# A vision tower on one core: the second attention's preparation, from a stage of its own to sets of four tiles inside the two attentions

## The chip, the cores and the metric

One core of a Trainium2 chip runs the whole program in one launch. The metric is the device time in microseconds (us), lower is better. The engines are TensorE (PE; its weight loads are PEld), VectorE (DVE), ScalarE (ACT), GpSimd (POOL) and the DMA queue of SyncE (SP). Each runs its own instructions in the order in which they are written; they are coupled by semaphores alone.

## The reference, cut to what matters

```
h = tok(x)                                     # 2 images, 64x64 tokens of 64 channels
h = concat([cls, h])                           # 4097 tokens per image
h = h + attention1(layernorm(h))               # q k^T over all keys, softmax, times x
h = h + ffn0(layernorm(h))                     # below
h = h + ssm(layernorm(h)); h = h + moe(layernorm(h))

ffn0(x):  g = rmsnorm(x, ln1_w)                # so rmsnorm of a layernorm
          q, k, v = g @ wq.T, g @ wk.T, g @ wv.T   # 4 query heads, 2 key/value heads of 16
          q, k = rotate(q), rotate(k)          # 8 angles, cos and sin by position
          y = causal_softmax(q k^T / 4) v      # the second attention
          x = x + y @ wo.T;  then 8 experts on rmsnorm(x)
```

## The kernel before

The tokens stand as 66 tiles of 128 (33 per image, `NT`), a token per partition. The **first attention** works through 18 groups of 456 queries (`AGT`, index `gi`, nine per image) with eight segments each (`SEG`, index `s_`). In a segment PE makes two pairs of score tiles (line 2087), up to three units of maxima for the next group (L2096) and the products with the values (L2106); ACT takes the exponentials (L2247) and DVE the maxima (L2404). PSUM bank 7 serves, in turn, the transposes of shifted queries (L2119, in segments 4 and 7) and those of finished output (L2129, in segment 1), which DVE adds to `H`.

The **preparation** of the second attention stands between the attentions and begins when the last output is in `H` (semaphore `a_o`). DVE makes the layer norm and the RMS norm of all 66 tiles, splits the rows into bf16 parts (`split_x`), PE transposes them (L285) and multiplies them by the stacked weights (L389), ACT copies. Then DVE rotates queries and keys and splits each number into three bf16 parts, written as six strips of 16 per head (L808 to L830, chunks of nine tiles), PE transposes these strings (L595), and ACT copies them to `QB` and `KB` (L715), 96 rows by token. `VB` holds the values with a column of ones.

The **second attention** has 330 steps (`steps`): for each of 18 groups of 456 queries the key tiles up to the diagonal, the first image's groups rising (steps 0 to 164), then the second's falling. In a step PE makes four score tiles (L623, one per head, three PSUM banks in turn), a quota of two or three units of maxima (L635, L639; two slots of two banks in turn, each freed when its reader is done), and the values of the step before last (L654). ACT takes four exponentials (L732), DVE the maxima (L840), and POOL blanks out what lies above the diagonal (L774, in masked steps), for which the values wait. Ahead of step 0 the maxima of the first group are made by themselves, and rows made from them go through a small DMA (L580). The second image's queries are first asked for by the quota in step 120.

## Time and profile before

| | us |
|---|---|
| median of 3 runs (lowest, highest) | 2938.12 (2929.13, 2939.49) |
| the profiled execution, its own time | 2935.39 |
| its span, first to last instruction | 2933.6 |
| PE busy over the span | 2487.6 (85%) |
| DVE busy | 2013.9 (69%) |
| ACT busy | 1337.6 (46%) |
| POOL busy | 279.1 (10%) |

A busy share is an average over stages that have different limits. By the trace the first attention lies at 240 to 875 us of the span, the preparation at 882 to 1084, the second attention from there to 2005, and the rest of the network behind it.

### The profile page before, as it was taken

How to read it: one execution, taken by the hardware profiler on the slowest of the kernel's cores; microseconds unless marked ns; L12 is line 12 of the kernel's file. 1: busy time of each engine (PE TensorE's matmuls, PEld its weight loads, DVE VectorE, ACT ScalarE, POOL GpSimd, SP SyncE). 2: the span in 40 equal slices, each digit the busy share in tenths (PEclk: the TensorE clock that was granted, in tenths of full speed). 3: DMA queues.
4: the chain of work that ended last, by engine and by line, in shares of the span. 5: the costliest groups of instructions: out<-in, count | busy, mean ns of one | idle time of the engine just before them, and what ended most of it. 6: DMA issues, size and time to landing. Idle time of an engine off the chain costs nothing.

```text
span 2933.6 us, 36846 instructions
## 1 busy us (share of the span) xinstructions
PE 2487.6 (85%) x13558; PEld 947.8 (32%) x13561; DVE 2013.9 (69%) x2884; ACT 1337.6 (46%) x2458; POOL 279.1 (10%) x308
## 2 busy tenths in 40 slices
PE   4359999999993658889999999998699985659999
PEld 1033333333332442223332333336233322243333
DVE  7495556655537768888888886553687878764555
ACT  3144443444443443456666667884333332133333
POOL 5600000000000100000000000004600002400000
PEclk8679999999995557999999999996899995669999
DMA  1200000000000000000000000000000000000000
GB/s 41 58 1 0 1 1 1 1 1 1 1 1 6 0 1 1 1 1 1 1 1 1 1 1 2 1 2 26 1 1 1 1 11 15 1 1 6 8 8 10
DMA packets 21714, 15.84 MB, mean 5 GB/s; under 512 B 19092, under 2 KB 20140, under 8 KB 21292
## 3 DMA queue, kind: packets, MB, share of 16 engines
q1 hardware_dynamic: 21548, 13.61, 1.6%
q8 instruction: 106, 1.74, 0.2%
q14 instruction: 60, 0.49, 0.1%
HBM read 9.21 MB, written 4.19 MB: 5 GB/s over the span
## 4 chain that ended last, share of the span: by engine, by line
PE 66%; DVE 21%; ACT 4%; issue 4%; POOL 3%; SPq 1%; DMA 1%; DVEq 0%; POOLq 0%; ACTq 0%; PEldq 0%
PE PS L654 8%; PE PS L623 8%; PE PS L2106 7%; PE PS L2087 7%; PE PS L635 7%; PE PS L1890 5%; DVE b_chunk_maxima L840 5%; PE PS L1157 5%; PE PS L1901 4%; DVE A L2404 3%; PE PS L2096 3%; PE PS L1181 3%; POOL A L2289 3%; PE PS L924 1%; DVE A L1321 1%
## 5 line engine op out<-in xcount | busy, mean ns | idle before, releaser
L840 DVE TENSOR_REDUCE b_chunk_maxima<-PS 128x2 f32<-128x1024 f32 (+3 forms) x612 | 668.8, 1133 | 186.3 <-PE PS L635 136.7
L732 ACT ACTIVATE A<-PS 128x456 f32<-128x456 f32 (+11 forms) x1320 | 579.8, 520 | 291.4 <-PE PS L623 290.2
L2404 DVE TENSOR_REDUCE A<-PS 128x1 f32<-128x1024 f32 x264 | 309.4, 1219 | 242.1 <-PE PS L2096 241.5
L2247 ACT ACTIVATE A<-PS 128x912 f32<-128x912 f32 x288 | 252.8, 928 | 334.7 <-PE PS L2087 334.7
L635 PE MATMUL PS<-A 96*128 96x512 bf16 (+3 forms) x1224 | 361.9, 375 | 28.9 <-DVE b_chunk_maxima L840 25.8
L623 PE MATMUL PS<-A 99*128 99x456 bf16 (+11 forms) x1320 | 353.2, 344 | 11.0 <-ACT A L732 5.1
L654 PE MATMUL PS<-A 128*17 128x456 f32 (+11 forms) x2640 | 297.7, 522 | 0.0
L2087 PE MATMUL PS<-A 64*128 64x456 f32 x1152 | 261.9, 573 | 0.6 <-ACT A L2253 0.5
L2106 PE MATMUL PS<-A,XN 128*64 128x456 f32 x1152 | 251.9, 559 | 0.0
L623 PEld LDWEIGHTS PS<-A 99*128 99x128 bf16 x1320 | 102.2, 97 | 355.1 <-ACT A L732 261.6
L1252 ACT ACTIVATE A<-PS 128x512 f32<-128x512 f32 (+1 forms) x187 | 109.3, 584 | 189.0 <-PE PS L1159 187.7
L1157 PE MATMUL PS<-A 64*128 64x512 f32 (+1 forms) x374 | 187.5, 610 | 8.2 <-DVE A L1321 7.3
L1836 DVE TENSOR_SCALAR A<-PS,A 128x512 f32<-128x512 f32 (+1 forms) x136 | 99.8, 734 | 133.1 <-PE PS L1890 133.0
L1159 PE MATMUL PS<-A 64*128 64x512 f32 (+1 forms) x374 | 187.5, 610 | 0.0
L1321 DVE TENSOR_TENSOR A<-PS,A 128x512 f32<-128x512 f32 (+1 forms) x187 | 125.3, 670 | 64.5 <-ACT A L1252 64.4
L1861 ACT ACTIVATE A<-PS,A 128x512 f32<-128x512 f32 (+1 forms) x136 | 91.7, 674 | 168.4 <-PE PS L1890 168.1
L1890 PE MATMUL PS<-A 64*128 64x512 f32 (+2 forms) x816 | 161.7, 529 | 0.9 <-ACT A L1064 0.9
L635 PEld LDWEIGHTS PS<-A 96*128 96x128 bf16 x1224 | 115.5, 100 | 145.2 <-DVE b_chunk_maxima L840 69.5
L2096 PE MATMUL PS<-A 128*128 128x512 f16 x528 | 143.7, 391 | 21.9 <-DVE A L2404 16.9
L2087 PEld LDWEIGHTS PS<-A 64*128 64x128 f32 x1152 | 98.9, 187 | 160.0 <-issue 103.6
L774 POOL TENSOR_SCALAR_AFFINE_SELECT A<-A 128x512 f32<-128x512 f32 (+11 forms) x82 | 44.4, 541 | 967.9 <-ACT A L732 967.9
L1327 DVE TENSOR_TENSOR A<-PS,A 128x512 f32<-128x512 f32 (+1 forms) x187 | 126.4, 676 | 8.6 <-DVE A L1321 2.6
(347 smaller groups left out, 2777.9 us busy)
## 6 DMA issues: line engine op xcount, KB each, us to landing
tokens_scratch<-A SPq DMA_DIRECT2D x1, 2048.0 KB, 6.3
H<-tokens_scratch SPq DMA_DIRECT2D x2, 992.0 KB
out_h<-H SPq DMA_DIRECT2D x15, 128.0 KB
A<-in_xpad SPq DMA_DIRECT2D x1, 1584.0 KB, 8.0
A<-in_g_w SPq DMA_DIRECT2D x2, 512.0 KB, 4.1
A<-in_f_w SPq DMA_DIRECT2D x1, 704.0 KB, 4.2
A<-in_f_sel SPq DMA_DIRECT2D x1, 704.0 KB, 6.2
A<-A SPq DMA_DIRECT2D x40, 3.0 KB
```

Of the source, the lines that this page charges most:

```text
L623: nc.tensor.matmul(PS[:, c % 3, lo:QG], KB[0:KR + 3, h // 2, b * NP + j * P:b * NP + (j + 1) * P], QB[b][0:KR + 3, h, g * QG + lo:(g + 1) ...
L635: ins = nc.tensor.matmul(PS[:, k + y, 0:w], QB[b][0:KR, h, t * P:(t + 1) * P], KB[0:KR, kv, b * NP + c * 512:b * NP + c * 512 + w], start= ...
L654: ins = nc.tensor.matmul(PS[32 * h:32 * h + HD + 1, 7, lo:QG], VB[:, b * NT + j, h // 2, :], PB[:, i % 4, h, lo:QG], start=(j == 0), stop= ...
L732: nc.scalar.activation(PB[:, i % 4, h, lo:QG], PS[:, c % 3, lo:QG], ACT.Exp).then_inc(b_ex, 1)
L840: nc.vector.tensor_reduce(MXB[:, t - query_tiles(n)[0], 2 * kv:2 * kv + 2, c], PS[:, k:k + 2, 0:w], AX.X, ALU.max).then_inc(b_s1f, 1)
L1157: nc.tensor.matmul(PS[:, n % 2, 0:w], f.w13[0:D, k * P:(k + 1) * P], XT[0:D, tok], start=True, stop=True)
L1890: ins = nc.tensor.matmul(PS[:, n % 3 * 2 + y, 0:w], wt[hs, p, :], x[hs, tok], start=st, stop=not st)
L2087: ins = nc.tensor.matmul(PS[:, 2 * s_ + h, 0:QG], KT[hs, b, k % KP, :], QT[hs, g * QG:(g + 1) * QG], start=True, stop=True)
L2096: ins = nc.tensor.matmul(PS[:, 2 * s_ + h, :], QPM[:, (b * NT + t) * P:(b * NT + t + 1) * P], XH[:, b, c * 1024 + h * 512:c * 1024 + (h + ...
L2106: ins = nc.tensor.matmul(PS[h * D:(h + 1) * D, 6, 0:QG], XN[:, b * NT + 2 * (k % KP) + h, :], PT[:, k % 4, h, :], start=(k % KP == 0), sto ...
L2247: nc.scalar.activation(PT[:, k % 4, :, :], PS[:, 2 * s_:2 * s_ + 2, 0:QG], ACT.Exp).then_inc(a_ex, 1)
L2404: nc.vector.tensor_reduce(MXA[:, b * NT + t, c:c + 1], PS[:, 2 * s_:2 * s_ + 2, :], AX.XY, ALU.max).then_inc(a_s1f, 1)
```

## The change

The preparation is cut into 18 sets (`SETS` = 9 per image): eight of four tiles and one of a single tile per image. Sets 0 to 7 are made while the first attention runs its second image (groups 10 to 17), sets 8 to 17 in steps 0 to 116 of the second attention. `a_item` and `plan_items` say where. For a set, POOL scales the rows (`set_piece` 0); PE transposes them in f32 (`set_columns`) and multiplies them by f32 weights (`set_rows`), no longer as bf16 parts; POOL rotates and splits (pieces 1 to 9, two instructions each, every one waiting for the one before); PE transposes the strings (`set_heads`, 24 transposes for four tiles); ACT copies after each of PE's parts (`set_columns_kept`, `set_rows_kept`, `set_heads_kept`). In the first attention these take their turn in bank 7, in the second a slot among those of the maxima. The norms of an image are made in thirds on DVE, POOL and ACT, in groups 9 and 10 and in steps 2 to 13; one pass serves both norms. Weights are loaded after the first image's output. At the seam PE waits for its own last products and copies, no longer for `a_o`. The buffers move (`QB`, `KB`, `VB`, `PB` and the scratch get other places in the same arenas).

```diff
+        def a_item(gi, s_):
+            k = gi - AG - 1
+            if k < 0 or k > SETS - 2:
+                return None
+            if s_ in (2, 3):
+                return ("columns", "rows")[s_ - 2], k, 0
+            if s_ in (0, 5, 6) and k:
+                return "strings", k - 1, (0, 5, 6).index(s_)
+            return None
...
+        def plan_items():
+            b_items.setdefault(0, []).append(("strings", SETS - 2, 0))
+            b_items.setdefault(1, []).append(("strings", SETS - 2, 1))
+            for s_ in range(SETS - 1, B * SETS):
+                at = 0 if s_ < SETS else 14 + 11 * (s_ - SETS)
+                b_pieces.setdefault(at, []).append((s_, 0))
+                for k in range(1, LAST_PIECE + 1):
+                    b_pieces.setdefault(at + 3 + k, []).append((s_, k))
+                for d_, item in ((1, ("columns", s_, 0)), (3, ("rows", s_, 0)), (13, ("strings", s_, 0)), (14, ("strings", s_, 1))):
+                    b_items.setdefault(at + d_, []).append(item)
+            for at, what in ((2, "sums"), (3, "centre0"), (4, "centre1"), (5, "centre2"), (7, "squares"), (9, "square sums"),
+                             (11, "deviations"), (13, "scales")):
+                b_norm[at] = what
...
+        def set_columns(pe, s_, bank):
+            n = len(set_tiles(s_)[1])
+            pe.wait_ge(b_str, s_ + 1)
+            for r in range(-(-n // 2)):
+                ins = nc.tensor.transpose(PS[:, bank, r * P:(r + 1) * P], X2b[:, 2 * r:2 * r + 2, :].rearrange("p t n -> p (t n)"),
+                                          ident[:, :])
+            ins.then_inc(b_t, 1)
+        def set_rows(pe, s_, bank):
+            n = len(set_tiles(s_)[1])
+            if s_ == 0:
+                pe.wait_ge(b_w, 1)
+            pe.wait_ge(b_st, s_ + 1)
+            for u in range(n):
+                ins = nc.tensor.matmul(PS[:, bank, u * P:(u + 1) * P], XTb[:, u // 2, :], wqkv[:, u % 2, :], start=True, stop=True)
+            ins.then_inc(b_q, 1)
+        def set_heads(pe, s_, part, bank):
...
+            pe.wait_ge(b_hs, s_ + 1)
...
+            for i, (c, y) in enumerate(lots_):
+                for u in range(n):
+                    src = q[:, u * NH + 2 * c + y, :, :] if c < 2 else k[:, u * NKV + y, :, :]
+                    at = (i % 2 * n + u) * P
+                    ins = nc.tensor.transpose(bank16(bank + i // 2)[0:KR, at:at + P], src.rearrange("p a n -> p (a n)"), ident16[:, :])
+            ins.then_inc(b_ht, 1)
...
+            for i, dst in enumerate(dsts):
+                ins = nc.scalar.copy(dst[0:KR, :, cols], bank16(bank + i)[0:KR, 0:2 * n * P].rearrange("p (h n) -> p h n", h=2))
+            ins.then_inc(b_hk, 1)
...
+            if k == 0:
+                if s_ % SETS == 0:
+                    pool.wait_ge(b_rcp, b + 1)
+                if s_:
+                    pool.wait_ge(b_t, s_)
+                tt(X2b[:, 0:n, :], XN[:, tl, :], b3(stat[:, 0, tl], D), ALU.mult).then_inc(b_str, 1)
+                pool.wait_ge(b_str, s_ + 1)
+                ch(tt(XN[:, tl, :], XN[:, tl, :], b3(stat[:, 3, tl], D), ALU.mult))
+            elif k == 1:
+                pool.wait_ge(b_qe, s_ + 1)
+                ch(nc.gpsimd.tensor_copy(VB[b][:, tb, :, 0:HD], qkv[:, 0:n, 96:P].rearrange("p t (h n) -> p t h n", h=NKV)))
+                ch(tt(r0, hi, si, ALU.mult))
...
+            elif k == 4:
+                ch(tt(hi, hi, r1, ALU.add))
+                if string_user(s_) is not None:
+                    pool.wait_ge(b_ht, parts_upto[string_user(s_)])
+                ch(spread(q, NH, 0, 6, 2, Q))
+            elif k == 5:
+                ch(tt(Qh, Qh, part_of(q, NH, 0), ALU.subtract))
+                ch(spread(q, NH, 1, 5, 2, Q))
...
+                spread(kk, NKV, 4, 5, 1, K).then_inc(b_hs, 1)
+                pool.wait_ge(b_hs, s_ + 1)
...
+        def norm_centre(pool, b, k):
+            ch = lambda ins: link(pool, p_ch, n_pool, ins)
+            tl = slice(b * NT + THIRDS[k][0], b * NT + THIRDS[k][1])
+            pool.wait_ge(b_sum, 3 * b + k + 1)
+            ch(nc.gpsimd.tensor_scalar(stat[:, 0, tl], stat[:, 0, tl], -1.0 / D, None, ALU.mult))
+            nc.gpsimd.tensor_tensor(XN[:, tl, :], H[:, tl, :], b3(stat[:, 0, tl], D), ALU.add).then_inc(b_cen, 1)
+        def norm_squares(act, b):
+            for k, (t0, t1) in enumerate(THIRDS):
+                act.wait_ge(b_cen, 3 * b + k + 1)
+                nc.scalar.activation(SQ[b][:, t0:t1, :], XN[:, b * NT + t0:b * NT + t1, :], ACT.Square).then_inc(b_sq, 1)
...
         def b_pe(pe):
-            pe.wait_ge(a_o, AGT + B)
-            prepare_pe(pe, b_str, b_t, b_st, (b_w, 1), wqkv, P, b_q, b_qe)
...
+            pe.wait_ge(a_ex, AGT * KP)
+            pe.wait_ge(a_s1f, len(slot_m))
+            pe.wait_ge(a_ot, AGT)
...
+            pool.wait_ge(b_in, 5 * 16)
+            ch(nc.gpsimd.tensor_tensor(wqkv, wqkv, lnw[:, 0:1].unsqueeze(2).to_broadcast([P, 2, P]), ALU.mult))
+            nc.gpsimd.tensor_scalar(wqkv[:, :, 0:D], wqkv[:, :, 0:D], float(HD) ** -0.5, None, ALU.mult).then_inc(b_w, 1)
+            for k in range(3):
+                norm_centre(pool, 0, k)
+            ch(nc.gpsimd.tensor_copy(neg16, neg))
+            for kv in range(NKV):
+                nc.gpsimd.memset(KB[0][96:99, kv, :], 1.0).then_inc(b_one, 1)
+                pool.wait_ge(b_one, kv + 1)
+            ch(nc.gpsimd.memset(VB[0], 1.0))
+            for s_ in range(SETS - 1):
+                for k in range(LAST_PIECE + 1):
+                    set_piece(pool, s_, k)
+            pool.wait_ge(a_o, AGT + B)
+            ch(nc.gpsimd.memset(VB[1], 1.0))
+            for kv in range(NKV):
+                nc.gpsimd.memset(KB[1][96:99, kv, :], 1.0).then_inc(b_one, 1)
+                pool.wait_ge(b_one, NKV + kv + 1)
...
+                for s_, k in b_pieces.get(i, []):
+                    set_piece(pool, s_, k)
+                if b_norm.get(i, "").startswith("centre"):
+                    norm_centre(pool, 1, int(b_norm[i][-1]))
         def b_dve(dve):
-            dve.wait_ge(a_o, AGT + B)
...
-            layer_norm(dve, NORM_B)
-            square_sums(dve, NORM_B2, lambda tl: nc.vector.tensor_tensor(XN[:, tl, :], XN[:, tl, :], b3(stat[:, 3, tl], D), ALU.mult))
-            split_x(dve, n_ln, Q2, Q2, b_str, None, rms)
...
+                    item = a_item(gi, s_)
+                    if item is not None:
+                        what, k, part = item
+                        bank7(*item)
+                        if what == "columns":
...
+                    if s_ == 3 and gi == AG:
+                        norm_sums(dve, 0)
+                    if s_ == 6 and gi == AG:
+                        norm_square_sums(dve, 0)
+                    if s_ == 0 and gi == AG + 1:
+                        norm_scales(dve, 0)
```

In the listings, `x4` is four instructions in a row; the numbers after L are lines of the kernel that is listed. On PE, in a group of the first attention's second image, before (segments 2 to 6; L2087 scores, L2096 maxima, L2106 values, L2119 shifted queries):

```order
L2106 MATMUL PS<-A,XN 64x456 x4
L2087 MATMUL PS<-A 128x456 x4
L2096 MATMUL PS<-A 128x512 x4
L2106 MATMUL PS<-A,XN 64x456 x4
L2087 MATMUL PS<-A 128x456 x4
L2096 MATMUL PS<-A 128x512 x4
L2119 MATMUL PS<-ident,A 128x128 x2
L2106 MATMUL PS<-A,XN 64x456 x4
```

The same engine and place in the changed kernel (L2231 scores, L2240 maxima, L2250 values, L589 and L600 a set's columns and rows, L616 strings, L2266 shifted queries):

```order
L589 MATMUL PS<-ident,OF 128x128 x2
L2250 MATMUL PS<-A,XN 64x456 x4
L2231 MATMUL PS<-A 128x456 x4
L2240 MATMUL PS<-A 128x512 x4
L600 MATMUL PS<-A,OF 128x128 x4
L2250 MATMUL PS<-A,XN 64x456 x4
L2231 MATMUL PS<-A 128x456 x4
L2240 MATMUL PS<-A 128x512 x4
L2266 MATMUL PS<-ident,A 128x128 x2
L2250 MATMUL PS<-A,XN 64x456 x4
L2231 MATMUL PS<-A 128x456 x4
L616 MATMUL PS<-ident,A 96x128 x8
```

Each of PE's parts of a set now stands between a segment's scores or maxima and its values.

On ACT in the same group of the changed kernel (L2402 exponentials, L626, L634 and L647 copies of columns, rows and strings, L2408 shifted queries, L2415 the group's output); before, only the L2402, L2408, L2410 and L2415 kinds stood here:

```order
L2402 ACTIVATE A<-PS 128x912 x4
L626 COPY OF<-PS 128x256
L2402 ACTIVATE A<-PS 128x912 x2
L634 COPY A<-PS 128x512
L2402 ACTIVATE A<-PS 128x912 x2
L2408 COPY A<-PS 128x256
L2410 ACTIVATE A<-A 128x2
L2402 ACTIVATE A<-PS 128x912 x2
L647 COPY A<-PS 96x2x512
```

A copy of a set is queued behind the exponentials of its segment and ahead of those of the next.

On POOL in the second attention's first steps of the changed kernel, pieces (L676 copies that widen, L694 to L705 arithmetic) stand between the selects (L961), where before selects alone followed one another:

```order
L694 TENSOR_TENSOR A<-A,OT 128x4x6x8
L695 TENSOR_TENSOR A<-A 128x4x6x8
L961 AFFINE_SELECT A<-A 128x4x128
L697 TENSOR_TENSOR A<-A,OT 128x4x6x8
L676 CAST A<-A 128x48x16
L961 AFFINE_SELECT A<-A 128x4x88
L702 TENSOR_TENSOR A<-A 128x4x64
```

A select whose exponentials are ready now stands behind the piece of the step before.

## Rows read from the trace of the kernel before

**Rows 1.** The page: TensorE's granted clock in 40 slices of the span, tenths

```profile
PEclk8679999999995557999999999996899995669999
```

**Rows 2.** Windows by stage: stretch, its us; each engine's busy us and count; PEclk; DMA

```profile
550.00:872.00 322.00, 314.62 (x1460) 110.19 (x1456) 176.49 (x260) 138.27 (x188) 0.00 (x0) 1.00 0.00 1
872.00:1078.00 206.00, 105.16 (x713) 81.87 (x711) 156.46 (x258) 87.28 (x117) 14.38 (x2) 0.56 0.01 3
1078.00:1300.00 222.00, 180.06 (x1019) 61.76 (x1017) 175.27 (x210) 91.75 (x204) 9.83 (x18) 0.83 0.00 1
1300.00:1550.00 250.00, 245.08 (x1597) 76.71 (x1593) 218.68 (x220) 172.88 (x389) 9.84 (x18) 1.00 0.00 1
```

**Rows 3.** Timeline, end of the first attention: start us, us, engine, line, operation [idle before]

```profile
877.69 0.27 PE L2135 MATMUL PS<-ident,A 128*8 128x128 f32 x1 [0.88 <-DVE A L2432]
...
881.79 0.21 DVE L2441 SCALAR_TENSOR_TENSOR H<-A,H 1x64 f32<-1x64 f32 x1
```

**Rows 4.** Timeline, start of the second attention's first maxima

```profile
1084.31 0.29 PE L635 MATMUL PS<-A 96*128 96x128 bf16 x1 [0.89 <-ACT A L715]
...
1085.02 0.78 DVE L840 TENSOR_REDUCE b_chunk_maxima<-PS 128x2 f32<-128x256 f32 x2
```

**Rows 5.** Timeline of TensorE, ahead of and in the first attention

```profile
188.60 0.61 PE L2057 MATMUL PS<-ident,A 128*128 128x128 bf16 x8 [0.31 <-ACT A L2226]
...
590.51 0.44 PE L2119 MATMUL PS<-ident,A 128*128 128x128 f32 x2
...
590.88 1.75 PE L2106 MATMUL PS<-A,XN 128*64 128x456 f32 x8
...
606.03 1.80 PE L2087 MATMUL PS<-A 64*128 64x456 f32 x8
...
626.48 1.80 PE L2087 MATMUL PS<-A 64*128 64x456 f32 x8
```

**Rows 6.** Groups by shape, whole span: busy us, mean ns of one, idle before

```profile
L1873 PE MATMUL PS<-A 128*128 128x264 f32 x8 | 3.9, 667 | 10.2 <-DVE A L1764 10.2
...
L1609 POOL TENSOR_TENSOR A<-A 128x384 f32<-128x384 f32 x22 | 21.9, 994 | 0.0
...
L1728 POOL CAST A<-A 128x1024 bf16<-128x1024 f32 x1 | 2.0, 2002 | 294.1 <-DMA A<-in_g_mask 294.1
...
L1108 POOL CAST A<-A 128x1408 bf16<-128x1408 f32 x1 | 1.4, 1356 | 3.4 <-DMA A<-in_f_sel 3.4
```

**Rows 7.** Timeline of POOL, two instructions of a chain

```profile
2428.70 0.24 POOL L1730 CAST A<-A 128x64 bf16<-128x64 f32 x1
2429.02 0.29 POOL L1732 TENSOR_TENSOR A<-A 128x64 f32<-128x64 f32 x1
```

**Rows 8.** Groups by shape, 872 to 1078 us

```profile
L715 ACT COPY A<-PS 96x768 bf16 x55 | 43.7, 794 | 57.8 <-PE PS L595 55.8
...
L338 DVE TENSOR_REDUCE stat<-H 128x18 f32<-128x1152 f32 x3 | 4.0, 1347 | 0.0
```

**Rows 9.** Timeline of ScalarE: exponentials, a table load, a copy

```profile
871.58 1.75 ACT L2247 ACTIVATE A<-PS 128x912 f32<-128x912 f32 x2 [1.66 <-PE PS L2087]
...
900.96 1.28 ACT L331 ACT_TABLE_LOAD   x1
...
2437.14 0.58 ACT L932 COPY A<-PS 128x512 f32<-128x512 f32 x1 [0.27 <-PE PS L924]
```

**Rows 10.** Windows of line 623 alone (PE, PEld; four matmuls are a step)

```profile
1250.00:1300.00 50.00, 13.22 (x52) 3.92 (x51) 0.93 0.00 1
1300.00:1350.00 50.00, 20.36 (x76) 5.82 (x76) 1.00 0.01 1
```

**Rows 11.** Timeline, POOL beside VectorE, and the same copy later

```profile
973.22 7.13 POOL L764 MEMSET A<- 3x8448 bf16 x1 [850.64 <-ACT A L399]
...
974.53 5.99 DVE L828 COPY A<-A 128x576 bf16<-128x576 bf16 x1
...
997.14 0.31 DVE L828 COPY A<-A 128x576 bf16<-128x576 bf16 x1
```

More of the change, by code:

```diff
@@ L411, in prepare_act @@
-        def prepare_act(act, t, kept, n, done, freed, dst):
-            for c in range(NCH):
-                stack_copies(act, c, t, kept, W)
-                if dst is not None:
-                    project_copies(act, c, n, done, freed, dst)
         NH, NKV, HD = 4, 2, 16
@@ new lines, in tower, with plan_bank7, take @@
+        plan_items()
+        bank7_free, bank7_at = [], {}
+        def plan_bank7():
+            def take(user, sem_, count):
+                bank7_at[user] = len(bank7_free)
+                bank7_free.append((sem_, count))
+            for half in range(2):
+                take(("shifted", 0, half), a_qt, half + 1)
+            for gi in range(AGT):
+                for s_ in range(SEG):
+                    if s_ == 1 and gi:
+                        take(("back", gi - 1, 0), a_fr, gi + (gi - 1) // AG)
+                    if s_ == 2 and gi == AG:
+                        take(("back last", 0, 0), a_fr, AG + 1)
+                    item = a_item(gi, s_)
+                    if item is not None:
+                        what, k, part = item
+                        if what == "strings":
+                            take(item, b_hk, 3 * k + part + 1)
+                        else:
+                            take(item, b_st if what == "columns" else b_qe, k + 1)
+                    if gi + 1 < AGT and s_ in (4, 7):
+                        take(("shifted", gi + 1, s_ // 7), a_qt, 2 * gi + 3 + s_ // 7)
+            take(("back", AGT - 1, 0), a_fr, AGT + 1)
+            take(("back last", 1, 0), a_fr, AGT + B)
@@ L547, in plan_slots @@
                     back_slot[back_at[i]] = take(b_fr, back_at[i] + 1)
+                for what, s_, part in b_items.get(i, []):
+                    if what == "strings":
+                        item_slot[what, s_, part] = take(b_hk, parts_upto[s_] - 1 + part)
+                    else:
+                        item_slot[what, s_, part] = take(b_st if what == "columns" else b_qe, s_ + 1)
             back_slot[AGT - 1] = take(b_fr, AGT)
@@ L698, in b_pe @@
                     back(back_at[i])
+                for what, s_, part in b_items.get(i, []):
+                    bank = slot(item_slot[what, s_, part])
+                    if what == "columns":
+                        set_columns(pe, s_, bank)
+                    elif what == "rows":
+                        set_rows(pe, s_, bank)
+                    else:
+                        set_heads(pe, s_, part, bank)
                 if i >= 2:
@@ L2132, in back_last @@
             def back_last(b):
-                pe.wait_ge(a_fr, (b + 1) * AG + b)
+                bank7("back last", b, 0)
                 nc.tensor.transpose(PS[0:8, 7, 0:P], OTL[:, (NT - 1) * P:(NT - 1) * P + 8], ident[:, :]).then_inc(a_ft, 1)
@@ L2160, in _ @@
                         back_last(0)
+                    item = a_item(gi, s_)
+                    if item is not None:
+                        what, k, part = item
+                        bank7(*item)
+                        if what == "columns":
+                            set_columns(pe, k, 7)
+                        elif what == "rows":
+                            set_rows(pe, k, 7)
+                        else:
+                            set_heads(pe, k, part, 7)
                     if gi + 1 < AGT and s_ in (4, 7):
@@ L2267, in _ @@
                         exps(gi * KP + 2 * s_ + k)
+                    item = a_item(gi, s_)
+                    if item is not None:
+                        what, k, part = item
+                        if what == "columns":
+                            set_columns_kept(act, k, 7)
+                        elif what == "rows":
+                            set_rows_kept(act, k, 7)
+                        else:
+                            set_heads_kept(act, k, part, 7)
                     if s_ == 0 and gi:
```

441 lines of the change are left out of this document (219 added, 222 removed).

## The prediction

> **What bounds the kernel now.** I read the windows by stage first. In the first attention TensorE is busy 314.6 of 322 us at a granted clock of 1.00, and in the second attention from 1300 us on 245.1 of 250 [rows 2]: there whatever is added to TensorE is paid in full, while ACT (138 and 173 us busy) and above all POOL (0 and 10 us) have room. The preparation, 872 to 1078 us, is bound by no single engine: DVE is busy 156 of 206 us, TensorE 105, at a clock of 0.56, nearly all of it at the lower of the two levels, 1.2 GHz. The slices of the page show the same trough [rows 1]. From 1078 to 1300 us TensorE (180 of 222) and DVE (175) wait for each other [rows 2].
>
> The timeline gives the edges. TensorE's last product of the first attention starts at 877.69 and DVE's last addition ends at 882.00 [rows 3]; the second attention's first matmul starts at 1084.31, its first maximum at 1085.02 [rows 4].
>
> **What the change removes.** The new seam lets TensorE go on to the first maxima once its last transposes are out (877.96), and DVE takes the first of them after its additions and one small memset, at about 882.3. So the first maximum moves from 1085.0 to 882.3: **202.7 us**. The lead and the small DMA behind it stay as they are.
>
> **What it adds on TensorE.** Two f32 transposes in the first attention push the next product back by 0.37 us [rows 5]: 0.4 for a set's columns. An f32 matmul of 128 by 128 by 264 columns takes 3.9/8 = 0.49 us [rows 6], so one of 128 columns 0.24 and four of them with their start 1.0. Eight bf16 transposes take 0.61 [rows 5]: 1.8 for the 24 of a set's strings. In the first attention there are 8 sets' columns and rows, 8 x 1.4 = 11, and 7 sets' strings, 13: **24 us**. In the second, 8 full sets and 2 small ones (0.5 each), 12, and 9 full sets' strings and 2 small ones, 17.5: **30 us**. The same work of before is inside the stage removed, and counted there.
>
> **What POOL needs, and its cover.** A set's chain from the rows kept to the strings is pieces 1 to 9, 18 instructions. Two-input arithmetic costs 0.29 us for 64 elements and 0.994 for 384 [rows 6, 7]: 2.2 ns an element, so 0.57 for 192, 0.71 for 256, 0.43 for 128; six, two and two of them make 5.7. A widening copy costs 0.24 for 64 and 1.356 for 1408 [rows 6, 7], 0.83 ns an element; 768, 512, three of 256 and three of 128 make 3.5. The gap between two chained instructions is 0.08 [rows 7], 1.4 in all. The chain is 10.6 us. One copy in the trace ran at 1.95 ns an element (1024 in 2.0 us, [rows 6]); at that rate it is 14. I take 10.6 to 14: the sizes lie among those rows, but rows of 8 or 16 elements and repeated operands are in none of them. The room is from the end of segment 3, which starts at 606.03, to the strings behind the scores and maxima of the next group, which starts at 626.48 [rows 5]: from about 610 to 630, 20 us. In the second attention it is nine steps; 13 steps take 50 us before 1300 and 19 after [rows 10], so 35 us early and 24 late, of which four selects take some 3. POOL is **hidden, 0 us**, with a margin of at least 6.
>
> **What ACT needs.** A string copy of 768 columns takes 0.79 us [rows 8], so one of 1024 about 1.05; 512 columns of f32 take 0.58 [rows 9]; a set costs ACT 0.4 + 0.6 + 3 x 1.05 = 4.1 us. In the first attention it idles 1.66 us for every 1.75 us of exponentials [rows 9], and a set brings one copy per segment at most: it fits; I give **5 us** for what still slips (0 to 25). In the second, the first strings item brings two copies, 2.1 us, into one step, and the fourth score of the next step needs an exponential behind them. A late step is 2.63 us [rows 10], of which ACT is busy 173/250 [rows 2], 1.8, leaving 0.8: I count 1.3 us for that item and 0.3 for the next, **14 us** over nine sets. The bounds are 0 and the whole of the copies.
>
> **The norms.** For an image DVE adds six reductions of 704 elements, 0.85 each by [rows 8], some 6 us with the reciprocals, ACT three squares of 0.7 and two table loads of 1.28 [rows 9]. In the first attention DVE has room, and the burst on ACT and the weights, loaded only after segment 2, hold TensorE up by **5 us**; in steps 2 to 13 DVE has none, and ACT's burst costs some 2 more: **8 us**.
>
> The **sum**: -202.7 + 24 + 5 + 5 + 30 + 14 + 8 = -117 us, against the profiled execution's own time of 2935.4: **2819 us**. That execution is 2.7 us under the median of 2938.1, so the change is -4%. Its own range is 2800 to 2838, from TensorE's prices at 20% either way and the two bounds on ACT.
>
> **The rivals.** My forecast has 54%.
>
> *POOL late (10%).* If rows of 8 and 16 elements more than double the price, and the chain takes 24 us, the strings come 4 us late in seven groups of the first attention and 3 us in the six late sets: +46, 2865 us. Against it: 10.6 to 14 from the rows, and POOL's emptiness.
>
> *Slower than before (3%).* The same mechanism carried on. With seven waits of (T - 20) and six of (T - 21) the gain of 117 is eaten at T = 29.5 us, 2.8 times my price; at T = 32 us it is 84 + 66 = 150 us, 2969 us. Only a pattern unlike any row would do that.
>
> *ACT's copies are not covered (9%).* If each holds TensorE for its whole length, 17 x 4.1 = 70 instead of 19: +51, 2870 us. The exponentials' chain with three banks speaks for it, ACT's idle share against.
>
> *VectorE held by POOL (9%).* A DVE copy of 576 elements took 5.99 us while POOL wrote for 7.13, and 0.31 later [rows 11]: so an instruction of the one can hold the other up. In steps 0 to 116 DVE has about eight preparations of maxima (seven small instructions) and seven outputs (two), 70 in all, each next to POOL's work; at 0.35 us each, half a POOL instruction, +25: 2844 us. The maxima themselves read PSUM, and nothing in the rows says that they are held. The Trainium skill (GPSIMD Engine Reference, Specifications) says that POOL's SBUF interfaces are shared with VectorE and names as the conflict instructions in a 2-port mode or with two SBUF inputs. By that rule the maxima, with one PSUM input, go free, and the row on the copy agrees with it.
>
> *The gaps take the work (15%).* Between 1078 and 1300 us TensorE idles 42 us and ran at the lower clock level up to there in part (0.83, [rows 2]). If the three early sets (10 us) and most of the norms fall into these gaps, and a warm TensorE gains in the first steps, it is 24 us less: 2795 us.
>
> That the change does not do what it says is no rival: the order of each engine shows the parts where they should be.
>
> **How the numbers follow.** The cases are 2819 (54%), 2795 (15%), 2844 (9%), 2865 (10%), 2870 (9%) and 2969 (3%). 2785 to 2868 leaves out the slower one, half each of the cases at 2865 and 2870 with their spread, and little below: some 15 to 20%. Half a per cent, 15 us, is about what a measurement of this kernel can tell from no change; all cases but one are beyond it on the fast side: faster 96%, same 1%, slower 3%.
>
> **What would show it.** The second attention's first maximum about 30 to 40 us later than 882 (the first attention being longer), not at 1085. Groups 10 to 17 of the first attention some 3.5 us longer each than before, with TensorE's idle time still a few per cent. POOL's 18 instructions in 11 to 14 us, and TensorE's wait ahead of the strings at nothing; waits there on POOL would prove the late case. In the second attention, TensorE's waits for ACT of about 1 to 2 us a set, next to the double copy; 5 a set would prove the uncovered case. A granted clock of 1.00 through the former trough but for some 20 to 50 us at the seam. I am wrong if POOL's small rows are dear, if a wait in bank 7's turn holds back shifted queries and with them the next group, or if a late select holds values in the masked steps.

## The result, and the profile after

The changed kernel takes **2819.39 us** (median of 4 runs, 2815.41 to 2820.46) against 2938.43 us for the kernel before (4 runs): a ratio of 0.960, 95% interval 0.958 to 0.962, or 119 us less. Its profiled execution took 2820.46 us, with a span of 2818.7 us, 114.9 us less than the span of before. The forecast was 2819.

The page of the changed kernel, slices of the span (TensorE's granted clock; POOL's busy tenths), answers to [rows 1]:

```profile
POOL 5600000032223221333000000024600012300000
PEclk9758999999999699999999999995999986579999
```

The trough of four slices at 5, 5, 5 and 7 has become one slice at 6, and POOL works in slices 9 to 19. The windows of the changed kernel over the stretches of [rows 2], with the same columns:

```profile
550.00:872.00 322.00, 314.04 (x1592) 123.52 (x1590) 189.42 (x267) 157.82 (x215) 90.38 (x154) 1.00 0.01 2
872.00:1078.00 206.00, 160.64 (x887) 59.81 (x883) 132.39 (x182) 84.79 (x169) 46.29 (x82) 0.83 0.00 1
1078.00:1300.00 222.00, 193.96 (x1301) 69.11 (x1302) 167.72 (x171) 136.74 (x290) 69.89 (x134) 0.99 0.00 1
```

From 872 to 1078 us TensorE is now 161 us busy instead of 105. The timeline of the changed kernel at the new seam answers to [rows 3, 4] (start us, us, engine, line; L2280 the last transpose of the first attention, L798 the first matmul of the maxima, L977 the first maximum):

```profile
905.92 0.27 PE L2280 MATMUL PS<-ident,A 128*8 128x128 f32 x1 [0.88 <-DVE A L2600]
906.13 0.22 PE L798 MATMUL PS<-A 96*128 96x128 bf16 x1
...
910.03 0.21 DVE L2609 SCALAR_TENSOR_TENSOR H<-A,H 1x64 f32<-1x64 f32 x1
910.34 0.21 DVE L970 MEMSET b_chunk_maxima<- 128x180 f32 x1
910.59 0.76 DVE L977 TENSOR_REDUCE b_chunk_maxima<-PS 128x2 f32<-128x256 f32 x2
```

The seam is as forecast: 0.35 us from the last addition to the first maximum, where there were 203. DVE's last addition starts at 910.03 instead of 881.79 [rows 3], 28.2 us later, and the first maximum at 910.59 instead of 1085.02 [rows 4], 174.4 us earlier.

**The balance**, by matching the same instruction in both traces (starts in us; the last rows are POOL's selects on masked steps of the second attention, step i being the i-th of its loop; a difference below zero is a lead):

| place | before | after | difference |
|---|---|---|---|
| first `back` of the first attention (L2129, L2274) | 269.62 | 277.44 | +7.82 |
| `back` of group 8, the last of the first image | 562.59 | 570.41 | +7.82 |
| `back` of group 15 | 816.89 | 839.96 | +23.07 |
| last addition of the first attention | 881.79 | 910.03 | +28.24 |
| first maximum of the second attention | 1085.02 | 910.59 | -174.4 |
| select of step 0 | 1110.36 | 936.01 | -174.4 |
| select of step 22 | 1207.37 | 1046.77 | -160.6 |
| select of step 52 | 1318.40 | 1176.16 | -142.2 |
| select of step 102 | 1449.20 | 1329.83 | -119.4 |
| select of step 160 | 1602.99 | 1493.77 | -109.2 |
| select of step 326 | 1995.29 | 1885.93 | -109.4 |
| end of the span | 2933.6 | 2818.7 | -114.9 |

So the first attention grew by 28.2 - 7.8 = 20.4 us, the stage gave 202.7, and the second attention grew by 174.4 - 109.2 = 65.1 us, all of it before step 160 and not given back behind it. The 7.8 us at the start arise ahead of all that is changed (the window of 180 to 200 us, for one, was granted 0.50 in this execution and 0.90 in that of before), and the same place differed by only 0.7 us in the execution of the kernel both, below, whose start is the same program. The tail's 5.7 lie behind the change. The two differ between executions, nearly cancel, and I don't count them to the change. 7.8 + 20.4 - 202.7 + 65.1 - 5.7 = -115.1, the span's difference but for rounding.

In the first attention, the timeline of TensorE in the changed kernel (one segment with eight transposes of strings, L616; L2231 scores, L2240 maxima, L2250 values):

```profile
755.90 1.04 PE L2240 MATMUL PS<-A 128*128 128x512 f16 x4
756.78 0.61 PE L616 MATMUL PS<-ident,A 128*96 128x128 bf16 x8
757.32 1.75 PE L2250 MATMUL PS<-A,XN 128*64 128x456 f32 x8
759.00 1.80 PE L2231 MATMUL PS<-A 64*128 64x456 f32 x8
```

and in the kernel before, maxima and values without anything between:

```profile
607.77 1.04 PE L2096 MATMUL PS<-A 128*128 128x512 f16 x4
608.73 1.75 PE L2106 MATMUL PS<-A,XN 128*64 128x456 f32 x8
```

From the maxima's start to the values' start it is 1.42 us with the eight transposes and 0.96 without them: there is no wait, and they cost 0.46 us, less than the 0.61 of their row, since its end overlaps the next instruction. POOL in the changed kernel, the ends of a set's chain of 18 instructions in that attention:

```profile
736.12 0.29 POOL L688 COPY A<-A 128x128 f32<-128x128 f32 x1 [28.28 <-ACT A L634]
736.49 0.60 POOL L689 TENSOR_TENSOR OT<-A 128x192 f32<-128x192 f32 x1
...
740.49 0.82 POOL L676 CAST A<-A 128x768 bf16<-128x768 f32 x1
...
746.29 0.29 POOL L676 CAST A<-A 128x128 bf16<-128x128 f32 x1
```

That is 746.58 - 736.12 = 10.5 us, and POOL had idled 28 us before it. In the second attention the waits tell more. TensorE's waits from step 0 to 160 (waiting line, what it waited for, total us, times, longest), in the kernel before:

```profile
PE PS L635 <- DVE b_chunk_maxima L840: 23.2, 45, 1.3
PE PS L672 <- DVE b_chunk_maxima L840: 5.7, 7, 2.2
PE PS L663 <- DVE b_chunk_maxima L840: 4.4, 7, 0.8
PE PS L623 <- ACT A L732: 0.3, 1, 0.3
```

and over the same steps in the changed kernel (L798 maxima, L616 strings, L829 preparation, L838 `back`, L600 rows, L589 columns, L785 scores):

```profile
PE PS L798 <- DVE b_chunk_maxima L977: 25.0, 41, 2.8
PE PS L616 <- DVE b_chunk_maxima L977: 8.2, 16, 0.8
PE PS L829 <- DVE b_chunk_maxima L977: 6.0, 8, 1.5
PE PS L838 <- DVE b_chunk_maxima L977: 5.8, 7, 2.2
PE PS L600 <- DVE b_chunk_maxima L977: 5.7, 9, 0.8
PE PS L589 <- DVE b_chunk_maxima L977: 4.6, 9, 0.6
PE PS L785 <- ACT A L891: 4.4, 7, 1.9
PE PS L798 <- ACT A L647: 3.5, 6, 1.1
```

33.6 us of waits became 63.2, and the windows of the same stretches (first before, then after) give the busy time:

```profile
1110.36:1602.99 492.63, 456.96 (x2840) 143.27 (x2838) 425.46 (x445) 292.69 (x659) 19.67 (x36) 0.96 0.00 1
```

```profile
936.01:1493.77 557.76, 492.88 (x3154) 169.44 (x3152) 433.81 (x453) 333.50 (x719) 118.02 (x242) 0.95 0.00 1
```

TensorE is busy 35.9 us more and waits 29.6 more. **18.5 us of the waits are new ones at the sets' own instructions**: L616, L600 and L589 wait for the slot of PSUM that VectorE's maximum has not yet freed. In the code, a step issues its last `max_scores`, then the set's item, and `values(i - 2)` only behind it, so the values, which need no slot, stand behind that wait. Of the 35.9 us of busy time 34.4 are rows of the sets' own instructions (L616 18.8, L600 10.9, L589 4.7).

### The profile page after: what moved, and what is told of

It reads as the page before. It is cut to its first block, busy times and chain, and to the rows that moved or that the text cites. A ratio compares the mean times of both kernels' runs of the same rounds, so it can differ in the third digit from the quotient of the medians.

```text
span 2818.7 us, 35749 instructions
## 1 busy us (share of the span) xinstructions
PE 2442.9 (87%) x13397; PEld 913.9 (32%) x13397; DVE 1883.6 (67%) x2660; ACT 1319.5 (47%) x2440; POOL 472.3 (17%) x687
## 3 DMA queue, kind: packets, MB, share of 16 engines
q8 instruction: 107, 1.75, 0.3%
## 4 chain that ended last, share of the span: by engine, by line
PE 69%; DVE 19%; ACT 4%; issue 3%; POOL 3%; SPq 1%; DMA 1%; DVEq 0%; POOLq 0%; ACTq 0%; PEldq 0%
PE PS L820 9%; PE PS L785 8%; PE PS L2250 7%; PE PS L2231 7%; PE PS L798 7%; DVE b_chunk_maxima L977 6%; PE PS L2034 5%; PE PS L1301 5%; PE PS L2045 4%; DVE A L2572 3%; PE PS L2240 3%; PE PS L1325 3%; POOL A L2456 3%; PE PS L1068 1%; DVE A L1465 1%
## 5 line engine op out<-in xcount | busy, mean ns | idle before, releaser
L977 DVE TENSOR_REDUCE b_chunk_maxima<-PS 128x2 f32<-128x1024 f32 (+3 forms) x612 | 669.8, 1133 | 243.5 <-PE PS L798 185.2
L2402 ACT ACTIVATE A<-PS 128x912 f32<-128x912 f32 x288 | 252.7, 928 | 307.4 <-PE PS L2231 307.4
L798 PE MATMUL PS<-A 96*128 96x512 bf16 (+3 forms) x1224 | 362.3, 376 | 37.1 <-DVE b_chunk_maxima L977 31.8
L785 PE MATMUL PS<-A 99*128 99x456 bf16 (+11 forms) x1320 | 354.8, 345 | 15.1 <-ACT A L891 9.2
L2231 PE MATMUL PS<-A 64*128 64x456 f32 x1152 | 261.7, 572 | 0.7 <-ACT A L2408 0.5
L2250 PE MATMUL PS<-A,XN 128*64 128x456 f32 x1152 | 251.9, 559 | 0.0
L785 PEld LDWEIGHTS PS<-A 99*128 99x128 bf16 x1320 | 102.5, 98 | 361.0 <-ACT A L891 251.4
L1396 ACT ACTIVATE A<-PS 128x512 f32<-128x512 f32 (+1 forms) x187 | 109.4, 585 | 189.0 <-PE PS L1303 187.7
L1465 DVE TENSOR_TENSOR A<-PS,A 128x512 f32<-128x512 f32 (+1 forms) x187 | 125.3, 670 | 65.2 <-ACT A L1396 65.1
L798 PEld LDWEIGHTS PS<-A 96*128 96x128 bf16 x1224 | 116.1, 100 | 152.9 <-DVE b_chunk_maxima L977 69.0
L2240 PE MATMUL PS<-A 128*128 128x512 f16 x528 | 143.9, 391 | 22.3 <-DVE A L2572 16.1
L961 POOL TENSOR_SCALAR_AFFINE_SELECT A<-A 128x512 f32<-128x512 f32 (+11 forms) x82 | 44.3, 540 | 645.7 <-ACT A L891 645.3
L2231 PEld LDWEIGHTS PS<-A 64*128 64x128 f32 x1152 | 99.0, 187 | 159.8 <-issue 115.0
```

The source lines that it names most:

```text
L785: nc.tensor.matmul(PS[:, c % 3, lo:QG], KB[b][0:KR + 3, h // 2, j * P:(j + 1) * P], QB[b][h // 2][0:KR + 3, h % 2, g * QG + lo:(g + 1) * Q ...
L798: ins = nc.tensor.matmul(PS[:, k + y, 0:w], QB[b][kv][0:KR, y, t * P:(t + 1) * P], KB[b][0:KR, kv, c * 512:c * 512 + w], start=True, stop= ...
L977: nc.vector.tensor_reduce(MXB[:, t - query_tiles(n)[0], 2 * kv:2 * kv + 2, c], PS[:, k:k + 2, 0:w], AX.X, ALU.max).then_inc(b_s1f, 1)
L2231: ins = nc.tensor.matmul(PS[:, 2 * s_ + h, 0:QG], KT[b][hs, k % KP, :], QT[hs, g * QG:(g + 1) * QG], start=True, stop=True)
L2240: ins = nc.tensor.matmul(PS[:, 2 * s_ + h, :], QPM[:, (b * NT + t) * P:(b * NT + t + 1) * P], XH[b][:, c * 1024 + h * 512:c * 1024 + (h + ...
L2250: ins = nc.tensor.matmul(PS[h * D:(h + 1) * D, 6, 0:QG], XN[:, b * NT + 2 * (k % KP) + h, :], PT[:, k % 4, h, :], start=(k % KP == 0), sto ...
```

## The experiments

Two theories of the second attention's 65 us stand against each other. **Theory 1:** some 36 us are TensorE's own work and some 29 are waits, most of them at the slots behind VectorE. **Rival A:** it is the order of ScalarE's copies, the double copy first, as the prediction had it. Rival B: the waits only move, and TensorE's work is all that counts. "Cost" below is the growth from the select of step 0 to that of step 160, against the kernel before, as in the table above (the changed kernel: 65.1); it leaves out the differing starts of the executions. How much it differs by itself can be read from chain_18 and chain_30 below, whose second attention is the same program as in the changed kernel: their costs are 70.9 and 66.9 us. The granted clock goes with it, as chain_18's window over steps 0 to 160 shows beside the changed kernel's 492.88 us busy at 0.95:

```profile
929.49:1493.00 563.51, 501.88 (x3154) 173.06 (x3152) 434.03 (x453) 333.52 (x719) 118.07 (x243) 0.93 0.00 1
```

So differences of cost under some 6 us, and of busy time under some 9 us, are not told from that of one execution to the next. The first attention repeats far better: it grew by 20.4 us in all seven executions that leave TensorE's order there as it is and make no chain late (the changed kernel, values_first, three_parts, both, pe_twice, mid and chain_18).

**values_first**

```diff
@@ b_pe, in the loop over steps
+                if i >= 2:
+                    values(i - 2)
                 for what, s_, part in b_items.get(i, []):
...
-                if i >= 2:
-                    values(i - 2)
```

> In the second attention TensorE takes step i-2's values before the set's instructions of step i instead of behind them; nothing else changes. Theory 1 (the second attention's +65 us is about 36 us of TensorE's own work and about 29 us of waits, 18 us of them where a set's instruction waits for its PSUM slot behind VectorE's maximum): the slot waits are covered by values' matmuls, the total falls by 8 to 18 us against the changed kernel, and the waits of set_columns, set_rows and set_heads for VectorE fall from 18.5 us to under 6 us. Rival A (the cost is ScalarE's double copy of a set's strings, which delays the exponentials): the slot waits may fall, but the total moves by less than 4 us. Rival B (only TensorE's own work counts, the waits merely move): 0, within 3 us, with the waits back under the values' or scores' lines.

2799.05 us (2797.53 to 2802.12), ratio 0.954 (0.951 to 0.957), 20 us less than the changed kernel. The cost fell from 65.1 to 46.4 us. Its waits over these steps:

```profile
PE PS L798 <- DVE b_chunk_maxima L977: 25.4, 42, 2.8
PE PS L785 <- ACT A L891: 9.8, 8, 1.5
...
PE PS L616 <- DVE b_chunk_maxima L977: 1.9, 5, 0.7
PE PS L600 <- DVE b_chunk_maxima L977: 0.6, 2, 0.5
```

The slot waits went from 18.5 to 2.5 us, and waits for ScalarE's exponentials took back 5.4. Waits fell by 10.2 us in all and TensorE's busy time by 9.2 (492.88 to 483.69, for the same 3154 instructions), which I had not expected; the granted clock was 0.96 for 0.95, and chain_18 shows that busy time moves by as much with the clock alone. Rival B is refuted: putting the values ahead of the items is worth 18.7 us of cost against the changed kernel, and 20 us or more against its two repeats. By the medians it is 20 us, or 14 against chain_18. About 10 us of that are waits shown by name; that the rest comes from the order too, by way of the clock, is not shown.

**three_parts**

```diff
         def set_parts(s_):
-            return 3 if s_ < IN_A else 2
+            return 3
...
-                for d_, item in ((1, ("columns", s_, 0)), (3, ("rows", s_, 0)), (13, ("strings", s_, 0)), (14, ("strings", s_, 1))):
+                for d_, item in ((1, ("columns", s_, 0)), (3, ("rows", s_, 0)), (13, ("strings", s_, 0)), (14, ("strings", s_, 1)), (15, ("strings", s_, 2))):
```

> The strings of each set of the second attention go in three items (steps 13, 14, 15 of the set) with one ScalarE copy of 1024 columns each, instead of two items with two copies and one. The work of TensorE and ScalarE is unchanged; one more slot is taken per set. Theory 1: ScalarE's double copy costs little, minus 0 to 5 us; one more slot wait per set (about 0.5 us x 10) takes back as much. Rival A (the double copy is the cost, priced at 14 us in the prediction): minus 8 to 14 us. Rival B: 0, within 3 us.

2818.13 us (2808.36 to 2820.24), ratio 0.959 (0.957 to 0.962): no change. The cost was 67.5 us to step 160 and 65.8 to step 224. In the trace the waits for ScalarE fell from 7.9 to 3.7 us, and those at the strings' slots rose from 8.2 (16 times) to 14.4 (29 times). Splitting the double copy does free TensorE of part of its waits for ScalarE, and the third slot wait takes that back. The 2.3 us by which the cost rose are within what executions differ by. Rival A's forecast of 8 to 14 us less did not come: the double copy is not the main cost.

**both**, the two edits together.

> Values ahead of the set's instructions and the strings in three items, together. Theory 1: the sum of the two runs, minus 10 to 22 us, as the third item's slot wait is covered too. Rival A: as three_parts alone, minus 8 to 14 us. Rival B: 0, within 3 us.

2794.20 us (2791.51 to 2798.19), ratio 0.952 (0.949 to 0.955): 25 us less than the changed kernel and the fastest here. The cost is 43.8 us, and 45.1 in both_first, whose second attention is the same program; 46.4 was that of values_first. With the slot waits covered (2.6 us in all), the third item no longer costs waits, and the waits for ScalarE are 8.8 instead of 13.7 us. That the third item gains something on top of values_first is likely from this, but 1 to 3 us of cost don't show it.

**pe_twice**

```diff
-            for r in range(-(-n // 2)):
+            for r in list(range(-(-n // 2))) * (1 if s_ < SETS - 1 else 2):
...
-            for u in range(n):
+            for u in list(range(n)) * (1 if s_ < SETS - 1 else 2):
...
-                for u in range(n):
+                for u in list(range(n)) * (1 if s_ < SETS - 1 else 2):
```

> In the second attention alone, every transpose and matmul of the ten sets' items is issued twice (the same result twice); copies, waits and POOL are unchanged. TensorE's share of the sets there is 36 us in the trace of the changed kernel. Theory 1 and Rival B: TensorE is the bound, the added work is paid in full, plus 30 to 42 us, all of it before step 127 of the second attention. Rival A (ScalarE's copies set the time around a set, TensorE's work lies beside them): plus 0 to 15 us.

2832.09 us (2820.99 to 2840.70), ratio 0.965 (0.962 to 0.968): 13 us above the changed kernel, and the cost rose by 20.6, from 65.1 to 85.7 (the two executions start some microseconds apart). The doubled 290 instructions (of 314; set 7's strings, in steps 0 and 1, are not doubled) added 24.0 us of busy time (492.88 to 516.93), not the 36 expected: the rows of the sets' instructions went from 34.4 to 58.6 us, so an instruction repeated behind its like adds less than the first. About 86% of the added busy time was paid, the rest taken out of the waits (L600's fell from 5.7 to 2.7 us). My expectation of 30 to 42 us failed. By the medians the 13 us would even fit Rival A's 0 to 15. It is the trace that speaks against Rival A: had the added work lain beside ScalarE's copies, idle time would have fallen by about as much as busy time rose, and it fell by 3.5 of 24.0 us, with the waits for ScalarE unchanged (8.1 us for 7.9). With costs that differ by 6 us by themselves, the 86% are rough.

**mid**, which has the three parts of three_parts as well.

```diff
                 half = (lo_ + hi_ + 1) // 2
                 scores(i, 0)
                 scores(i, 1)
+                for what, s_, part in b_items.get(i, []):
+                    bank = slot(item_slot[what, s_, part])
...
                     nc.scalar.activation(PB[:, i % 4, h, lo:QG], PS[:, c % 3, lo:QG], ACT.Exp).then_inc(b_ex, 1)
+                    if h == 1:
+                        for what, s_, part in b_items.get(i, []):
...
```

> The strings in three items as in three_parts, and in the second attention TensorE takes the set's instructions of a step behind the step's second score, ahead of the maxima, and ScalarE takes its copy behind the step's second exponential instead of the fourth. Theory 1 (the cost beyond TensorE's work is waits for a slot behind VectorE): the slot then is that of a maximum issued a whole step's end earlier, so the slot waits fall below 6 us as in values_first, and the total comes within 6 us of both. Rival (the order of ScalarE's copies against the exponentials is what is left): the copy now delays the third and fourth exponentials of its own step, TensorE's waits for ScalarE grow above 12 us, and the gain over the changed kernel is under 10 us.

2796.97 us (2793.83 to 2803.13), ratio 0.952 (0.951 to 0.954), 3 us from both; the cost was 49.4 us. The items take their slots ahead of the step's maxima here. The slot waits are gone (0.3 us at L601), but the next maxima wait for ScalarE's copy, and twice a set's columns wait for POOL (1.4 us). TensorE's waits in mid:

```profile
PE PS L799 <- DVE b_chunk_maxima L979: 20.8, 38, 2.8
PE PS L799 <- ACT A L648: 14.0, 27, 1.0
```

A wait at a slot can be dodged by two different orders, either takes 18 to 19 us off the cost (65.1 to 46.4, and 67.5 of three_parts to 49.4), and what is left changes its name. The rival of that run saw the waits for ScalarE rightly (16.3 us), and the total wrongly.

**both_first**

```diff
@@ first attention, behind the maxima of a segment
+                    for k in range(2):
+                        at = gi * KP + 2 * s_ + k - 2
+                        if at >= 0:
+                            values(at // (AG * KP), at)
                     item = a_item(gi, s_)
...
-                    for k in range(2):
-                        at = gi * KP + 2 * s_ + k - 2
...
```

> The kernel both, and in the first attention too the values are taken ahead of the set's instructions and of the shifted queries. Theory (the first attention's 20 us for the sets are TensorE's own work, with no waits to cover): 0, within 4 us, against both. Rival (part of the 20 us is pipeline fill or a wait hidden in the busy time): minus 5 to 10 us.

2813.51 us (2810.01 to 2826.33), ratio 0.960 (0.958 to 0.962): **19 us slower than both** by the medians, where I had expected nothing. The same move that gains some 20 us in the second attention loses 16 in the first. By the `back` transposes, eight groups of the first image, which have no set, lose 5.0 us (0.6 a group, from the shifted queries that stand behind the values now too), and the second image's part grows by 31.7 us instead of 20.4, together 16.3; the rest is in the starts of the two executions. TensorE's windows over the groups of the second image, first both, then both_first:

```profile
563.26:897.25 333.99, 325.55 (x1668) 129.09 (x1666) 184.31 (x265) 166.83 (x225) 99.66 (x172) 1.00 0.01 2
```

```profile
570.83:916.11 345.28, 334.05 (x1667) 126.26 (x1666) 181.52 (x265) 166.97 (x225) 98.98 (x172) 1.00 0.01 2
```

8.5 us of the 11.3 are busy time at the same count and a granted clock of 1.00, 2.8 are idle time. Both parts can be placed. The timeline of a segment of the first image, first both (the shifted queries, L2267, ahead of the values), then both_first (behind them):

```profile
320.83 1.04 PE L2241 MATMUL PS<-A 128*128 128x512 f16 x4
321.71 0.38 PE L2267 MATMUL PS<-ident,A 128*128 128x128 f32 x2
...
323.70 1.80 PE L2232 MATMUL PS<-A 64*128 64x456 f32 x8
```

```profile
323.98 1.04 PE L2241 MATMUL PS<-A 128*128 128x512 f16 x4
324.95 1.75 PE L2251 MATMUL PS<-A,XN 128*64 128x456 f32 x8
326.63 0.44 PE L2267 MATMUL PS<-ident,A 128*128 128x128 f32 x2
327.00 1.80 PE L2232 MATMUL PS<-A 64*128 64x456 f32 x8
```

From the maxima's start to the scores' start it is 2.87 us in the one and 3.02 in the other, without a wait in either. The same comparison gives 0.15 us for a set's columns, 0.20 for its rows and 0.13 for eight transposes of strings: an item costs that much more between values and scores than between maxima and values. The second image has 8 columns, 8 rows, 21 strings and 16 shifted queries, 7.9 us of the 8.5; what in TensorE makes the difference is not settled. The idle part has a name: at the start of a group the scores now wait for ScalarE's copy of the shifted queries, eight times in each image, 3.3 us in all for each, where the values had covered that copy (in both there is no such wait). So there was a wait to cover, and the old order covered it.

**chain_18 and chain_30** lengthen POOL's chain in the first attention by repeating its widening copies, twice and five times more.

```diff
             def spread(st, nh, first, stop, step, x):
...
+                for _ in range(5 if s_ < SETS - 1 else 0):
+                    ch(nc.gpsimd.tensor_copy(dst, src))
                 return nc.gpsimd.tensor_copy(dst, src)
```

> In the first attention alone, each of POOL's widening copies for the strings is issued three times (the same result), which lengthens a set's chain from the 10.5 us of the changed kernel's trace by about 8 us to 18.5 us. The prediction gave the chain 20 us of room. Theory (POOL is hidden there): 0, within 4 us, and TensorE waits for nothing of POOL. Rival (POOL's work holds VectorE up, and with it the first attention): VectorE's instructions with operands in SBUF grow further, from 0.42 us to 0.6 us or more for each that meets a copy, and the first attention gets 5 to 15 us longer.

2813.14 us (2809.81 to 2819.66), ratio 0.958 (0.956 to 0.959). The chain took 18.1 us (729.65 to 747.73 in the trace) and the first attention grew by 20.4 us, exactly as in the changed kernel, with no wait of TensorE for POOL. A chain of nearly double length costs nothing there. VectorE's addition of two operands (L2586, the changed kernel's L2584) took 476 ns on the mean instead of 542, so that rival did not come either. The median is 6 us under the changed kernel's with nothing made shorter: a measure of what medians of four runs are worth here.

> As chain_18, with each widening copy of the first attention issued six times: about 20 us more, a chain of 30.5 us. By the prediction's late case (seven waits of T minus 20 us) the strings come 10.5 us late in seven or eight groups: plus 70 to 84 us, with as much wait of TensorE ahead of the strings' transposes, for POOL. If the room is wider than 20 us, it is 7 or 8 times the difference less; if other work of a group can go on behind the strings' transposes, it is less too, since TensorE's queue is in order only from there on.

2892.92 us (2885.20 to 2902.18), ratio 0.985 (0.983 to 0.988). The chain took 29.0 us (709.68 to 738.66), and the late case came true. TensorE in chain_30, its waits and then its timeline around one of them:

```profile
PE PS L616 <- POOL A L678: 58.2, 7, 9.5
```

```profile
780.15 1.04 PE L2242 MATMUL PS<-A 128*128 128x512 f16 x4
789.62 1.06 PE L616 MATMUL PS<-ident,A 128*96 128x128 bf16 x8 [8.43 <-POOL A L678]
790.61 3.31 PE L2252 MATMUL PS<-A,XN 128*64 128x456 f32 x8
793.85 2.53 PE L2233 MATMUL PS<-A 64*128 64x456 f32 x8
796.31 1.04 PE L2242 MATMUL PS<-A 128*128 128x512 f16 x4
```

Seven waits of 8.3 us on the mean (7.7 to 9.5): the room is about 29.0 - 8.3 = 20.7 us (19.9 to 21.6 by single sets), where the prediction had 20. Over groups 10 to 16 the stretch is 343.61 us instead of 267.90, which is 75.7 more: 58.2 of waits and 17.6 of busy time (262.76 to 280.35), at a granted clock of 0.90 instead of 1.00. The values behind the wait took 3.31 us instead of 1.75, the rate of the lower level of 1.2 GHz, and 5.7 us later all is as before. A wait of 8.3 us thus costs 10.8. My expectation of 70 to 84 us came out by errors that cancel: the chain was 1.5 us shorter than meant and the room 0.7 wider, and the clock was not in it.

## Why the prediction was right, and where it was not

**What the change removes.** -202.7 us, and measured 202.7 (203.0 to 0.35 us between last addition and first maximum). The step was right.

**First attention.** Forecast 24 + 5 + 5 = 34 us, measured 20.4, so 13.6 too much. All three terms are mis-sized. By the `back` transposes a group with strings, columns and rows grows by 2.4 to 2.6 us, where the forecast had about 3.2 of TensorE's work: the string transposes were priced by the length of their row, 0.61 us for eight [rows 5], and cost 0.46 by the shift of the values behind them. With group 10, which has columns and rows alone (1.6 us), TensorE's 24 us come to 19 at most. ScalarE's slip and the norm, 5 us each, are the larger miss: all that is left for them is the 1.5 us of group 9, which has the norm and no set.

**Second attention.** Forecast 30 + 14 + 8 = 52 us, measured 65.1. TensorE's busy time grew by 35.9 where 30 were forecast, 34.4 of it in the rows of the sets. The step that failed is "the first strings item brings two copies": as a mechanism it is there (7.9 us of waits for ScalarE, against 0.3, for 14 forecast), but it was made the only wait, and three_parts, which splits it, gained nothing by itself. What was left out is that an item in this attention takes its turn among the slots of the maxima, and that TensorE is in order: 18.5 us of waits, of which values_first took away 16. The prediction's own words on [rows 2], that TensorE and DVE wait for each other there, should have led to it. What the second image's norms cost of their 8 us no run separates.

**The sum was right for a reason that is partly luck.** 34 + 52 = 86 us forecast, 20.4 + 65.1 = 85.5 measured: 13.6 too much in the first attention, 13.1 too little in the second. That the two agree to half a microsecond is luck once more: with the costs of chain_18 and chain_30, the same program there, the second figure would be 91.3 or 87.3. The sign and the size of the whole were safe all the same, since the removed stage was read from the trace to a few tenths, and what was put back was less than half of it by either reading. The forecast's sign for the clock did not come: 20 to 50 us at the lower level at the seam were expected, and 0.83 over the 206 us from 872 to 1078 is some 70.

**The rivals.** POOL late did not come: the chain is 10.5 us (forecast 10.6 to 14, so just under it), and chain_18 and chain_30 confirm the room of 20 us and the price of exceeding it. The slower case, on the same mechanism, would set in sooner than I wrote, since the clock joins in: at 10.8 us paid for 8.3 of lateness, 13 places late by T - 20.5 eat 117 us at T = 27.4 us and not at 29.5, if those of the second attention pay alike, which was not tried. VectorE held by POOL is real and, in the second attention, small: over steps 0 to 160 its casts take 229 ns instead of 184 and its small subtractions 239 instead of 175, which is 24 x 0.045 + 16 x 0.064 = 2.1 us, not 25. The gaps did not take the work; they grew from 33.6 to 63.2 us. The case of copies that hold TensorE for their whole length, 2870 us, is refuted by 7.9 us of waits where it had 70.

## What to carry to other kernels

When work is moved into a loop that an in-order engine runs, price not only the instructions but where each one's own wait will stand, and what without such a wait is queued behind it. Put what needs nothing ahead of what needs a buffer; it was worth 14 to 20 us here. But look at what it covers where it stands: in the first attention the values covered ScalarE's copy of the queries, no item waited for its bank, and the same reordering lost 16 us. So it is to be tried loop by loop. And before a few microseconds are explained, look at how much two executions of the same stretch differ; here it was 6 us in one loop and nothing in the other. And read a stage's price from the shift of the next instruction, not from the length of a row.

## What the runs showed that I had not expected

- **Which of VectorE's instructions POOL holds up.** In the changed kernel VectorE's addition of two operands in SBUF (L2584) took 0.69 us beside POOL's product of two such operands, and 0.42 us in the kernel before:

```profile
621.00 0.59 POOL L691 TENSOR_TENSOR OT<-A 128x192 f32<-128x192 f32 x1
```

```profile
620.30 0.17 DVE L2579 TENSOR_REDUCE A<-A 128x2 f32<-128x10 f32 x1
620.50 0.44 DVE L2580 TENSOR_TENSOR A<-A 128x2 f32<-128x2 f32 x1
...
621.18 0.69 DVE L2584 TENSOR_TENSOR A<-A 128x256 f32<-128x256 f32 x1
```

  The reduction ahead of it, with one operand, took its usual 0.17. But one operand does not exempt: in the same attention VectorE's scaling of two elements (L2581) took 0.57 us instead of 0.17 three times beside POOL's product (L683), and in the second a cast of one operand (L992) up to 0.62 instead of 0.18. At the seam POOL wrote for 7.28 us from 911.46 on, and VectorE's maxima of two times 1024 elements from PSUM took 2.36 us at 916.06, as in the kernel before. The Trainium skill (GPSIMD Engine Reference, Specifications) states that POOL and VectorE share their SBUF interfaces and names VectorE's instructions with two SBUF inputs, or in a 2-port mode, as the cases of contention; on the addition the trace agrees. Whether the scaling and the casts, and the copy of [rows 11], fall under the second case the trace does not show.
- **Behind a single wait of about 8 us the granted clock was down.** In chain_30 all seven waits (7.7 to 9.5 us) were followed by values that took 2.72 to 3.31 us instead of 1.75, and a wait cost 2.5 us more than its length on the mean. Short waits don't keep it up either: in the changed kernel's second attention, whose waits are 2.8 us at most from step 0 on, the mean granted clock was 0.95.
- **Busy time of the same instructions differs, for two reasons.** With the place in the queue: 8.5 us more in both_first at a granted clock of 1.00 in both traces, 0.13 to 0.20 us for each item that was moved. And with the clock: the same second attention was busy 492.88, 496.50 and 501.88 us at 0.95, 0.94 and 0.93 (the changed kernel, chain_30, chain_18). The 9.2 us less in values_first, at 0.96, cannot be put down to the order alone.
